# Sums of five chunks: copied by ScalarE and completed by accumulating transfers, with a third place for x

**Profile.** One profiled execution on the slowest core, in us unless ns is written; L12 is line 12 of the kernel. 1 busy time (PEld: TensorE's weight loads), 2 busy tenths in 40 slices (PEclk: granted clock), 3 DMA queues, 4 the chain that ended last, 5 costly groups with the idle time before them and its releaser, 6 DMA issues.

```text
span 938.4 us, 11794 instructions
## 1 busy us (share of the span) xinstructions
PE 909.8 (97%) x4614; PEld 454.1 (48%) x4614; DVE 518.8 (55%) x1102; ACT 327.5 (35%) x455; POOL 146.2 (16%) x179
## 2 busy tenths in 40 slices
PE   4899999999999999999999999999999999999997
PEld 2455455545444454545545454554545454554544
DVE  4554444447898867684746346374645652333416
ACT  5767777743443322130312215133333410010101
POOL 2112222242233001010111021222210100000000
PEclk9999999999999999999999999999999999999999
DMA  9999999967775865634362376566465198666421
GB/s 370 393 370 372 382 384 382 398 208 285 275 254 201 286 238 210 258 135 179 127 235 110 103 301 206 179 226 219 166 235 161 43 340 312 180 211 192 160 110 45
DMA packets 83366, 221.48 MB, mean 236 GB/s; under 512 B 21360, under 2 KB 60784, under 8 KB 62832
## 3 DMA queue, kind: packets, MB, share of 16 engines
q1 hardware_dynamic: 73616, 183.52, 54.9%
q0 software_dynamic: 5888, 33.56, 9.2%
q10 hardware_dynamic: 3808, 3.67, 1.2%
HBM read 159.91 MB, written 56.62 MB: 231 GB/s over the span
## 4 chain that ended last, share of the span: by engine, by line
PE 70%; DMA 16%; DVE 5%; ACT 4%; issue 2%; POOL 1%; SPq 0%; ACTq 0%; DVEq 0%
PE bank L864 57%; DMA arena<-in_adj 13%; PE bank L814 6%; PE bank L699 5%; ACT field L928 3%; DMA field<-s_slabs 2%; DMA x_between_layers<-arena 1%; DVE stats L1097 1%; DVE arena L1280 1%; DVE arena L1296 1%; DVE field L1330 0%; DMA arena<-in_x 0%; ACT arena L977 0%; DVE arena L1351 0%; PE bank L692 0%
## 5 line engine op out<-in xcount | busy, mean ns | idle before, releaser
L864 PE MATMUL bank<-field 128*128 128x512 fp8e4 x2688 | 585.1, 379 | 3.2 <-DVE field L1206 2.2
L864 PEld LDWEIGHTS bank<-field 128*128 128x128 f16 x2688 | 262.5, 98 | 316.5 <-DVE field L1206 3.2
L699 PE MATMUL bank<-field 128*128 128x512 fp8e4 x1024 | 230.9, 383 | 1.7 <-DVE field L1144 1.1
L699 PEld LDWEIGHTS bank<-field 128*128 128x128 f16 x1024 | 100.9, 99 | 117.6 <-issue 5.4
L928 ACT ACTIVATE field<-arena,tiny 128x2048 fp8e4<-128x2048 f32 x64 | 128.1, 2002 | 49.9 <-DMA arena<-in_adj 49.9
L1383 DVE TENSOR_TENSOR arena<-bank,arena 128x512 f32<-128x512 f32 x48 | 32.9, 690 | 156.0 <-PE bank L864 108.6
L1031 ACT ACTIVATE arena<-arena,pooled_unit 128x512 f16<-128x512 f32 x47 | 32.6, 718 | 171.2 <-DVE arena L1383 107.6
L1023 ACT COPY arena<-bank 128x512 f32<-128x512 f32 x36 | 20.4, 582 | 187.3 <-PE bank L864 187.2
L977 ACT ACTIVATE arena<-arena,ln_bias,ln_scale 128x256 f32<-128x256 f32 x96 | 49.7, 588 | 71.0 <-DVE ln_bias L1308 71.0
L1388 DVE SCALAR_TENSOR_TENSOR arena<-arena,pooled_unit 128x512 f16<-128x512 f32 x47 | 34.2, 748 | 64.9 <-ACT arena L1031 64.9
L814 PE MATMUL bank<-slots,arena 128*128 128x256 f16 x576 | 67.0, 273 | 0.7 <-DVE arena L1498 0.7
(11 more groups left out here) (110 smaller groups left out, 544.6 us busy)
## 6 DMA issues: line engine op xcount, KB each, us to landing
arena<-in_adj SPq DMA_DIRECT2D x64, 1024.0 KB, 7.0
field<-s_slabs SPq DMA_DIRECT2D x60, 1024.0 KB, 5.1
s_slabs<-field POOLq DMA_DIRECT2D x24, 1024.0 KB, 5.1
x_between_layers<-arena SPq DMA_DIRECT2D x24, 512.0 KB, 3.3
arena<-x_between_layers SPq DMA_DIRECT2D x24, 512.0 KB, 5.4
arena<-in_x SPq DMA_DIRECT2D x8, 512.0 KB, 4.8
s_slabs<-field SPq DMA_DIRECT2D x4, 1024.0 KB, 5.0
raw_blocks<-field SPq DMA_DIRECT2D x4, 1024.0 KB, 9.8
```

Of the source, the lines that this page charges most:

```text
L699: done = nc.tensor.matmul(bank_[:, :], g[:, j, s, c * P:(c + 1) * P], columns(ch, j), start=(first and s == 0), stop=(last and s == 1))
L864: done = nc.tensor.matmul(bank[BANK_OF[k]][:, :], t_at(layer, b)[:, T_PLACE[k], q, h, :], rhs[:, CHUNKS[layer - 1][b] * CT + q, :], start= ...
```

**Starting point.**

| | before |
| --- | --- |
| median of three runs | 943.02 us |
| the profiled execution's own time / its span | 940.42 us / 938.4 us |
| TensorE matmuls busy | 909.8 us (97%) |
| VectorE / ScalarE / GpSimd busy | 518.8 / 327.5 / 146.2 us |
| granted TensorE clock, whole run | 0.998 |
| VectorE add of `fetch_pooled` (L1351) | 10 of 0.68 us, from 227.6 to 287.5 us |
| ScalarE copy of one bank (L1023) | 0.582 us |
| VectorE idle ahead of the add of x at 250.44 us, for x | 2.48 us |

**Reference program.**

```python
h = jnp.maximum(_layernorm(x, axis=-1), 0.0)
x = x + _L0_gnn_ref(h, adj, L0_gnn_weightr, L0_gnn_weightd, L0_gnn_bias)   # leaky_relu(A @ (h W) + bias)
h = jnp.maximum(_layernorm(x, axis=-1), 0.0)
x = x + _L1_gnn_ref(h, adj, L1_gnn_W, L1_gnn_b)                            # (A @ h) W.T + b
h = jnp.maximum(_layernorm(x, axis=-1), 0.0)
x = x + _L2_gnn_ref(h, adj, L2_gnn_W, L2_gnn_b)                            # tanh((A @ h) W.T + b)
h = jnp.maximum(_layernorm(x, axis=-1), 0.0)
x = x + _L3_gnn_ref(h, adj, deg[..., None], L3_gnn_W, L3_gnn_b)            # relu((A @ h + h) W + b)
```

**Patch.** ScalarE copies each half of the sum of chunks 3 to 7 from its bank into `pooledT` (`copy_acc`). GpSimd then issues a transfer for each half that adds the partial sum onto it in SBUF (`add_partials`): from `partial_in` in SBUF for chunk 3, from `partial_dram` for the others, and TensorE waits for both transfers ahead of the transposes. Banks come free with the copy. `fetch_pooled`, its ten adds, and the earlier loads of the partial sums are gone from VectorE and GpSimd. Chunk 3 is accumulated for one half of the channels and then for the other. x of layer 0 has a third place, so that a chunk's x is loaded one chunk further ahead, and chunk 2's before the layer's end.

```diff
+        x_third = slots[:, 0:2].rearrange("p s k c -> p (s k) c")
+
+        def x_of(layer, i, s):
+
+            n = 2 * i + s
+            if layer == 0 and 2 <= n <= 5:
+                return (x_third, x[:, 0], x[:, 1], x_third)[n - 2]
+            return x[:, s]
...
+            sp.wait_ge(hT_done, T // 2)
+            sp.wait_ge(partial_copied, len(UNITS) - 2)
+            sp.dma_start(x_third, rows_of(x_in, 2)).then_inc(x_in_sb[0], 16)
...
+            def load_x_input(n):
+
+                sp.wait_ge(x_stored[(n - 3) % 2], 16 * ((n - 3) // 2 + 1))
+                sp.wait_ge(g_made, n - 2)
+                sp.wait_ge(x_in_sb[n % 2], 16 * (n // 2))
+                sp.dma_start(x_of(0, n // 2, n % 2), rows_of(x_in, n)).then_inc(x_in_sb[n % 2], 16)
...
-            def load_partials(ch):
-                for v, u in enumerate(stored):
-                    if UNITS[u][0] == ch:
+            def add_partials(ch):
+
+                for c in range(KT):
+                    pool.wait_ge(acc_taken, 2 * (ch - STREAMED) + c + 1)
+                    if ch == STREAMED:
+                        src = partial_in[:, c, :]
+                    else:
+                        u = [u for u in stored if UNITS[u][:2] == (ch, c)][0]
+                        v = stored.index(u)
                         pool.wait_ge(partial_stored[v % 2], 16 * (v // 2 + 1))
-                        pool.dma_start(partial_in[:, UNITS[u][1], :], partial_dram[v]).then_inc(partial_loaded, 16)
-
-            def load_behind(ch):
-
-                pool.wait_ge(pooled_added, 2 * (ch + 1 - STREAMED))
-                load_partials(ch + 1)
...
             rsqrt(0)
-            load_behind(3)
+            add_partials(3)
             remove_diagonal(3)
             rsqrt(1)
-            load_behind(4)
+            add_partials(4)
             remove_diagonal(4)
             rsqrt(2)
             rsqrt(3)
-            load_behind(5)
+            add_partials(5)
             remove_diagonal(5)
             spill_plain(2)
             rsqrt(4)
-            load_behind(6)
+            add_partials(6)
             remove_diagonal(6)
             rsqrt(5)
             remove_diagonal(7)
+            add_partials(7)
             rsqrt(6)
...
-                    pe.wait_ge(pooled_added, 2 * (ch + 1 - STREAMED))
+                    pe.wait_ge(pooled_whole[ch], 16 * KT)
...
+            pe.wait_ge(partial_copied, len(UNITS))
+            for c in range(KT):
+                first = first_left[STREAMED, c]
+                if c == 1:
+                    pe.wait_ge(pooled_unit_made, 2)
+                for j in range(first, T):
+                    done = pool_half(acc(STREAMED)[c], STREAMED, c, j, j == first, j == T - 1)
+                    if (c, j) in ((0, 22), (1, 26)):
+                        untranspose(1 + c)
+            done.then_inc(acc_done, 1)
...
-            for ch in range(STREAMED, NCH - 1):
-                if ch == STREAMED:
-                    pe.wait_ge(partial_copied, len(UNITS))
-                    pe.wait_ge(pooled_unit_made, 2)
-                else:
-                    pe.wait_ge(pooled_made, 4)
-                    if ch > 4:
-                        pe.wait_ge(pooled_added, {5: 2, 6: 4}[ch])
+            for ch in range(STREAMED + 1, NCH - 1):
+                pe.wait_ge(pooled_made, 4)
+                if ch > 4:
+                    pe.wait_ge(acc_taken, {5: 2, 6: 4}[ch])
...
-            pe.wait_ge(pooled_added, 6)
+            pe.wait_ge(acc_taken, 6)
...
+            def copy_acc(ch):
+                if ch == STREAMED:
+                    act.wait_ge(partial_copied, len(UNITS))
+                act.wait_ge(y_done, ch - 1)
+                for c in range(KT):
+                    act.wait_ge(acc_done, ch - (STREAMED - 1) + (c if ch == NCH - 1 else 0))
+                    nc.scalar.copy(pooledT[:, ch % 2, c, :], acc(ch)[c][:, :]).then_inc(acc_taken, 1)
+
             for ch in range(STREAMED):
                 copy_pooled(ch)
             for b in range(2):
                 act.wait_ge(partial_stored[b], 16 * ((len(stored) + 1 - b) // 2))
             for b in range(NC - 1):
+                if b == 2:
+                    copy_acc(5)
                 bend(2 * b)
                 if b > 0:
                     t_high_both(b - 1)
+                if b == 1:
+                    copy_acc(4)
                 bend(2 * b + 1)
                 normalize(2 * b)
+                if b == 2:
+                    copy_acc(6)
+                if b == 0:
+                    copy_acc(3)
                 t_high_upper(b)
                 normalize(2 * b + 1)
             bend(2 * NC - 2)
             t_high_both(NC - 2)
+            copy_acc(7)
...
+                    act.wait_ge(x_stored[1], 16 * NC)
...
-            def fetch_pooled(ch):
-
-                if ch == STREAMED:
-                    dve.wait_ge(partial_copied, len(UNITS))
-                else:
-                    dve.wait_ge(partial_loaded, 16 * KT * (ch - STREAMED))
-                dve.wait_ge(y_done, ch - 1)
-                for c in range(KT):
-                    dve.wait_ge(acc_done, ch - (STREAMED - 1) + (c if ch == NCH - 1 else 0))
-                    V.tensor_tensor(pooledT[:, ch % 2, c, :], acc(ch)[c][:, :], partial_in[:, c, :], ALU.add) \
-                        .then_inc(pooled_added, 1)
-
             for b in range(NC - 1):
-                if b == 2:
-                    fetch_pooled(5)
                 scale(2 * b)
                 if b == 0:
                     scales_of_roots()
                 if b > 0:
                     t_both(b - 1)
-                if b == 1:
-                    fetch_pooled(4)
                 add_update(2 * b)
                 scale(2 * b + 1)
                 norm_scales(2 * b)
-                if b == 2:
-                    fetch_pooled(6)
                 add_update(2 * b + 1)
-                if b == 0:
-                    fetch_pooled(3)
                 t_upper(b)
                 norm_scales(2 * b + 1)
             scale(2 * NC - 2)
             t_both(NC - 2)
-            fetch_pooled(7)
```

More of the change, by code:

```diff
@@ L318, in build @@
         pooled_made = sem("pooled_made")
-        pooled_added = sem("pooled_added")
+        pooled_whole = {ch: sem(f"pooled_whole{ch}") for ch in range(STREAMED, NCH)}
+        acc_taken = sem("acc_taken")
         conv_made = sem("conv_made")
@@ L418, in store_x @@
                 sp.wait_ge(x_made, layer * NCH + 2 * i + s + 1)
-                sp.dma_start(rows_of(x_dram if layer < 3 else out, ch), x[:, s]).then_inc(x_stored[s], 16)
+                sp.dma_start(rows_of(x_dram if layer < 3 else out, ch), x_of(layer, i, s)).then_inc(x_stored[s], 16)
             def load_x(layer, i, s):
@@ L426, in load_x @@
                     sp.wait_ge(g_made, 2 * (before - 1) + s + 1)
-                sp.dma_start(x[:, s], rows_of(x_in if layer == 0 else x_dram, ch)).then_inc(x_in_sb[s], 16)
+                sp.dma_start(x[:, s], rows_of(x_dram, ch)).then_inc(x_in_sb[s], 16)
+            def load_x_input(n):
[3 more added lines that the diff above has]
+                sp.dma_start(x_of(0, n // 2, n % 2), rows_of(x_in, n)).then_inc(x_in_sb[n % 2], 16)
             def load_block(i, which, src, k):
@@ L474, in _ @@
                         store_x(0, i, s)
-                    if i < NC - 1:
-                        load_x(0, i + 1, s)
+                    if 2 * i + s + 3 < NCH:
+                        load_x_input(2 * i + s + 3)
                     if i == 0 and s == 0:
@@ L573, in _ @@
                     store_partial(u)
-            def load_partials(ch):
-                for v, u in enumerate(stored):
-                    if UNITS[u][0] == ch:
+            def add_partials(ch):
[6 more added lines that the diff above has]
+                        v = stored.index(u)
                         pool.wait_ge(partial_stored[v % 2], 16 * (v // 2 + 1))
-                        pool.dma_start(partial_in[:, UNITS[u][1], :], partial_dram[v]).then_inc(partial_loaded, 16)
-            def load_behind(ch):
-                pool.wait_ge(pooled_added, 2 * (ch + 1 - STREAMED))
-                load_partials(ch + 1)
+                        src = partial_dram[v]
+                    pool.dma_start(pooledT[:, ch % 2, c, :], src, accum_op=ALU.add).then_inc(pooled_whole[ch], 16)
             def remove_diagonal(ch):
@@ L770, in _ @@
             nc.tensor.matmul(maxes_all[:, :], power[0:4, :], maxes_diag[0:4, :], start=True, stop=True).then_inc(maxes_made, 1)
-            untransposed_behind = {(3, 20): 1, (3, 30): 2}
+            pe.wait_ge(partial_copied, len(UNITS))
[8 more added lines that the diff above has]
+            done.then_inc(acc_done, 1)
+            untransposed_behind = {}
             for ch in range(STREAMED + 1, NCH):
@@ L839, in wait_for_bank @@
                     if k in (3, 4):
-                        pe.wait_ge(pooled_added, 2 * (NCH - 1 - STREAMED))
```

(12 more changed lines are left out.)

**Forecast.** TensorE was taken to set the time. New waits of 3.5 us less 3.0 us of old ones won gave some 0.5 us more, leaning to 943.7 us, range 940.8 to 946.8.

**After the run.** Change in run time: +1.5%.

The changed kernel takes 956.97 us (954.17 to 958.91, four runs) against 942.64 us before (941.43 to 944.04, four runs): 14.3 us more, a ratio of 1.0154 with a 95% interval of 1.0127 to 1.0181. The forecast was 943.7 us, in a range that ended at 946.8. The profiled execution took 958.91 us, with a span of 957.1 us and a granted TensorE clock of 0.989 over the whole of it, where it had been 0.998.

The account below looks back on a forecast made before the run.

Parts of the forecast that it names:

- 3.5 us of new waits: TensorE ahead of the transposes: about 2 us of waiting at chunk 6 and about 1.5 us at chunk 7.
- what the rest of the change gives: Around layer 1's start: VectorE, rid of ten adds and its wait for x, frees TensorE of all 3.0 us of waits.
- where ScalarE stands: Chunk 6: normalization starts at about 267.4 us, ends at 269.5, and two copies behind it end at 270.7.
- the landing of an accumulating transfer: Between issue and transposes: 3.1 us, as for plain loads, hardly quicker; about 2 us only in the strongest opposing case.
- the place of chunk 6 in the traffic: Chunk 6: second transfer lands at about 274.3 us, transposes are due at 272.0, so TensorE waits about 2 us.
- the sum held for a plain transfer: Chunk 7: diagonal removal, issues and landing take 5.1 us against 3.62 us of product, so TensorE waits about 1.5 us.
- chunk 5 in time: Chunks 3 to 5: they have 9 us and more and should be in time, with no wait put down.

**Why the prediction was wrong.**

**The main cause.** Putting a transfer between the copy of a sum and its transposes made TensorE wait. With the ten transfers left out the kernel took 937.6 us, with them 957.0 us, before the change 942.6 us. The waits are 12.0 us (1.96, 5.79 and 4.26 us ahead of the transposes of chunks 5, 6 and 7), and the lower clock behind them adds some 6 us; 3.6 us of older waits went away. The prediction had 3.5 us of new waits, for chunks 6 and 7 alone, and nothing for the clock.

**Right, but for a small term: what the rest of the change gives.** It was said that TensorE's 3.0 us of waits for VectorE around the start of layer 1 would go and that no more could be won. They went, and 0.6 us more, a wait for a scale ahead of chunk 3's sum that the forecast had not counted. With the transfers left out the profiled span fell from 938.4 to 934.6 us, 3.8 us, close to these 3.6 us; the medians, 943.4 and 937.6 us, put it at 5.7 us.

**Right: where ScalarE stands.** ScalarE's copies of chunk 6 were expected to run from 269.5 to 270.7 us, behind the normalization. With the transfers left out they started at 269.44 us and took 1.04 us, and TensorE needed them at 271.54 us, without a wait. ScalarE is not what is late there.

**Wrong: the landing of an accumulating transfer.** The forecast took it as 3.1 us, the landing of plain loads of the same 256 KB, and said only that it could hardly be less. It was 5.7, 7.8 and 4.8 us for chunks 5 to 7. Turned into plain transfers at the same places they landed in 3.2, 6.3 and 2.9 us and the kernel took 948.4 us, so accumulating alone costs 8.5 us. With nothing else moving, the DMA engines were busy 7.7 us per MB with accumulating transfers and 3.1 us with plain ones, and GpSimd took 1.06 us to issue one instead of 0.58 us. The Trainium skill (DMA: Bandwidth & Descriptors, SDMA does more than copy) lists an addition of two streams among the operations of units inline with the data. That a transfer with such an addition is slower is shown by the runs. The same page of the Trainium skill (Anatomy of one DMA — SWDGE (gpsimd) path) fits a transfer issued by GpSimd as about 2.0 us plus the bytes over 436 GB/s, an estimate of 2.6 us for 256 KB. The plain landings of 2.9 and 3.2 us come near it; the plain one of 6.3 us at chunk 6, and the accumulating ones of 4.8 to 7.8 us, do not.

**Wrong: the place of chunk 6 in the traffic.** The 3.1 us were the median of eight loads of the kernel before; chunk 6's own took 4.3 us (2.9 and 5.6 us, the later one issued together with SyncE's load of x). After the change the transfer can only be issued when the sum is ready, which is behind that load. There even plain ones took 6.3 us, the second of the two 6.5 us, and TensorE waited 5.72 us, where 2 us were forecast with 3.1 us; the 3.4 us between the landings account for nearly all of that. Reading the three weights again later took some 1 us off the plain landing and nothing measurable off the time (948.7 and 948.4 us). SyncE's load and store of x, issued 0.7 and 0.3 us ahead of the transfers in that kernel, are left as the likely cause, untested. For chunk 7, where the traffic was light, the sum held for a plain transfer: 1.5 us forecast, 1.81 us measured, 4.26 us with accumulation.

**Wrong: chunk 5 in time.** The forecast dismissed chunks 3 to 5 as having 9 us and more between the end of their sums and their use. Chunk 5 had 9.7 us (about 255.8 to 265.5 us), but its copies stood behind ScalarE's normalization, which ended at 258.7 us. They ended at 259.6 us, and GpSimd issued the two transfers from 259.44 us on:

```profile
256.60 2.08 ACT L1008 ACTIVATE arena<-arena,ln_bias,ln_scale 128x256 f32<-128x256 f32 x4 [1.03 <-DVE ln_bias L1357]
258.58 1.04 ACT L1071 COPY arena<-bank 128x512 f32<-128x512 f32 x2
259.44 1.81 POOL L606 DMA_DIRECT2D arena<-partial_sums  x2 [3.66 <-ACT arena L1071]
```

The second landed at 267.4 us, 7.3 us after its issue and 1.96 us after TensorE wanted to begin. With plain transfers in their place chunk 5 was in time, so what failed here is again the landing.

**Missed: the clock behind a wait.** Nothing was put down for it. Behind the waits of 1.96, 5.79 and 4.26 us TensorE worked for 3.4, 3.8 and 5.4 us at a granted clock of 0.50, 1.2 GHz for 2.4. Half of these 12.6 us is lost, 6.3 us. With matmuls put into the waits the clock stayed up and the time fell from 957.0 to 952.5 us, although the waits and their filling were 1.4 us longer. The Trainium skill (TensorE: Matmul & The Clock Gate, Part 1: The HAM clock gate) says that the clock of TensorE is gated to one of two levels by its own activity; the rows agree, as 0.50 and 1.00 are the levels in the trace, and the clock fell in the unfilled waits or just behind them and stayed up in the filled ones.

**The third place for x** was rightly taken as no loss. With it taken back, beside the same transfers, the kernel took 961.0 us, 4 us more, though the intervals of the two ratios just overlap.

**What to carry to other kernels.**

An addition that one busy engine makes in 0.68 us is not made free by handing it to a transfer: here it put a copy, an issue of 1.06 us and a landing of 4.8 to 7.8 us between sum and use, and the engine that sets the time had only 3.6 to 9.7 us of other work meanwhile. A transfer whose input is ready only at the last moment has its whole landing on the path, where the plain loads of before were issued early. Take its duration from accumulating transfers at the same place in the traffic, not from the median of plain loads elsewhere. And price a new wait of TensorE with what follows: here the clock added half of the waits' length again.

**What the runs showed of the hardware.**

- An accumulating transfer of 256 KB kept the 16 DMA engines 2.5 times as long per byte as a plain one (7.7 and 3.1 us per MB), came in 64 more packets, and took GpSimd 1.06 us to issue, not 0.58 us.
- From one SBUF place to another, with accumulation (chunk 3), the two transfers landed in 3.4 and 4.3 us; plain ones at the same place in 2.3 and 2.6 us.
- A wait of 1.96 us was followed by the lower clock in the changed kernel; one of 1.81 us, with plain transfers, was not (the eight transposes behind it took 1.10 us), nor was one of 0.72 us with the weights read later (42 matmuls behind it in 9.23 us, as before).
- In two kernels with the same accumulating transfers the second one for chunk 6 landed in 8.9 us with the loads of the weights beside it, and in 7.0 us without them.
